# Moving the rank matmul and the expert weights' low halves in a gated cross-attention and mixture-of-experts block

### Which function is being tuned?

```python
# x: (4, 512, 512), ctx: (4, 512, 128)
kv  = ctx @ W_k.T + b_k
out = einsum('bij,bjd->bid', layernorm(x), kv)
sim = einsum('bid,bjd->bij', out, kv) * 512 ** -0.5
sim = (sim - mean(sim)) * rsqrt(var(sim) + 1e-6) * gamma + beta
x   = x + tanh(g_xattn) * softmax(sim)

h      = layernorm(x)                        # 2048 tokens
scores = softmax(h @ gate_weight.T)          # 8 experts
w, idx = top_k(scores, 2);  w = w / (sum(w) + 1e-20)
y = sum over the two: w * (silu(h @ w_gate[e].T) * (h @ w_up[e].T)) @ w_down[e].T     # width 352
y = y + (silu(h @ sw_gate.T) * (h @ sw_up.T)) @ sw_down.T                             # width 704
x = x + tanh(g_ffn) * y
```

### What does the change do?

ScalarE makes the high half straight from the loaded chunk (scaled and rounded in one pass) for every expert, not only for the last; the in-place scaling goes. VectorE makes the low half of every chunk (chunk times scale, minus the high half, in one pass), as it did for the last expert; GpSimd makes none. On TensorE the rank matmul goes from the middle of a pair step to its end; on VectorE `route_place(m)` goes into step `m + 1`, and the second gate of the shared layer moves ahead of the logits. On ScalarE the exponentials of the attention come later in the step, and on GpSimd the scatters come after the normalisation's work.

```diff
...
@@ -408,12 +407,6 @@
             pool.memset(fill, 0).then_inc(constants_made, 1)
             pool.wait_ge(constants_made, 10)
 
-            def eighth_low_half(i):
-
-                pool.wait_ge(eighth_high, i + 1)
-                w = wr[:, i // EIGHTHS, :, (i % EIGHTHS) * CHUNK:(i % EIGHTHS + 1) * CHUNK]
-                pool.tensor_tensor(w[:, 1, :], stage[:, i % STAGES, :], w[:, 0, :], ALU.subtract).then_inc(eighth_low, 1)
-
             def third_low_half(m, k):
 
                 U = THIRDS * m + k
@@ -459,29 +452,21 @@
                         in_=slot_entry[:, m, t, c, :], in_offset=None).then_inc(slots_scattered, 16)
 
             def step(m):
-                n, i = m + 1, EIGHTHS * m
+                n = m + 1
                 if m == 1:
 
                     pool.wait_ge(cleared, 48)
                 if m:
                     third_low_half(m - 1, 2)
+                root_x1(n)
+                tokens_low_half(n)
+                if m:
                     scatter(m - 1, 0)
-                eighth_low_half(i)
-                root_x1(n)
-                eighth_low_half(i + 1)
-                if m:
                     scatter(m - 1, 1)
-                tokens_low_half(n)
-                eighth_low_half(i + 2)
                 third_low_half(m, 0)
                 if n < NPAIR - 1:
                     root_sims(n + 1)
-                eighth_low_half(i + 3)
-                eighth_low_half(i + 4)
                 third_low_half(m, 1)
-                eighth_low_half(i + 5)
-                eighth_low_half(i + 6)
-                eighth_low_half(i + 7)
 
             root_sims(0)
             root_x1(0)
@@ -632,19 +617,10 @@
                             act.wait_ge(tokens_stored[t], 16 * NPAIR)
                             act.wait_ge(x1_stored[t], 16 * NPAIR)
                 high = wr[:, e, 0, u * CHUNK:(u + 1) * CHUNK]
-                if e == E - 1:
-                    act.activation(high, stage[:, i % STAGES, :], ACT.Copy, scale=WSCALE).then_inc(eighth_high, 1)
-                else:
-                    act.activation(stage[:, i % STAGES, :], stage[:, i % STAGES, :], ACT.Copy, scale=WSCALE)\
-                       .then_inc(eighth_scaled, 1)
-                    act.wait_ge(eighth_scaled, i + 1)
-                    act.activation(high, stage[:, i % STAGES, :], ACT.Copy).then_inc(eighth_high, 1)
+                act.activation(high, stage[:, i % STAGES, :], ACT.Copy, scale=WSCALE).then_inc(eighth_high, 1)
                 if i and i + 2 < EXPERT_CHUNKS:
 
-                    if i - 1 >= EXPERT_CHUNKS - EIGHTHS:
-                        act.wait_ge(last_low_made, i - (EXPERT_CHUNKS - EIGHTHS))
-                    else:
-                        act.wait_ge(eighth_low, i)
+                    act.wait_ge(eighth_low, i)
                     load_eighth(i + 2)
 
             def third_tanh(m, k):
@@ -699,12 +675,12 @@
                 split_eighth(i + 3)
                 third_tanh(m, 1)
                 split_eighth(i + 4)
-                if n + 1 < NPAIR:
-                    exp_sims(n + 1)
                 third_high(m, 1)
                 exp_router(m)
                 third_tanh(m, 2)
                 split_eighth(i + 5)
+                if n + 1 < NPAIR:
+                    exp_sims(n + 1)
                 third_high(m, 2)
                 split_eighth(i + 6)
                 split_eighth(i + 7)
@@ -825,13 +801,12 @@
                     dve.scalar_tensor_tensor(ws[0:HALF, 1, last:to], stage_s[0:HALF, c, last - at:SCHUNK], WSCALE,
                                              ws[0:HALF, 0, last:to], ALU.mult, ALU.subtract).then_inc(shared_low_made, 1)
 
-            def last_low(u):
-
-                i = EXPERT_CHUNKS - EIGHTHS + u
+            def weight_low(i):
+
                 dve.wait_ge(eighth_high, i + 1)
-                w = wr[:, E - 1, :, u * CHUNK:(u + 1) * CHUNK]
+                w = wr[:, i // EIGHTHS, :, (i % EIGHTHS) * CHUNK:(i % EIGHTHS + 1) * CHUNK]
                 dve.scalar_tensor_tensor(w[:, 1, :], stage[:, i % STAGES, :], WSCALE, w[:, 0, :],
-                                         ALU.mult, ALU.subtract).then_inc(last_low_made, 1)
+                                         ALU.mult, ALU.subtract).then_inc(eighth_low, 1)
 
             def third_gate(m, k):
 
@@ -1046,7 +1021,7 @@
                    .then_inc(tables_ready, 1)
 
             def step(m):
-                n, q = m + 1, m + 2
+                n, q, i = m + 1, m + 2, EIGHTHS * m
                 attention_add(n)
                 third_gate(m, 0)
                 if m == 0:
@@ -1054,10 +1029,14 @@
                 attention_var(n)
                 third_hidden(m, 0)
                 attention_norm(n)
+                weight_low(i)
                 if m == 0:
                     shared_low(5)
+                else:
+                    route_place(m - 1)
                 if q < NPAIR:
                     attention_x_stats(q)
+                weight_low(i + 1)
                 if m:
                     shared_out(m - 1, 0)
                 else:
@@ -1066,19 +1045,24 @@
                 if q < NPAIR:
                     attention_stats(q)
                     attention_scale()
+                weight_low(i + 2)
                 if m:
                     shared_out(m - 1, 1)
+                third_gate(m, 1)
                 if q < NPAIR:
                     attention_logits(q)
+                weight_low(i + 3)
+                third_hidden(m, 1)
                 route_choose(m)
-                third_gate(m, 1)
+                weight_low(i + 4)
                 if q < NPAIR:
                     attention_top(q)
-                third_hidden(m, 1)
-                route_place(m)
                 third_gate(m, 2)
+                weight_low(i + 5)
                 third_hidden(m, 2)
                 half_low_half(m)
+                weight_low(i + 6)
+                weight_low(i + 7)
 
             dve.memset(ws[HALF:P, 1, SHARED - H:SHARED], 0.0).then_inc(pad_cleared, 1)
             center(0)
@@ -1108,29 +1092,30 @@
             for m in range(NPAIR - 1):
                 step(m)
 
-            m = NPAIR - 1
+            m, i = NPAIR - 1, EIGHTHS * (NPAIR - 1)
+            route_place(m - 1)
             route_choose(m)
             route_place(m)
             third_gate(m, 0)
             third_hidden(m, 0)
-            last_low(0)
+            weight_low(i + 0)
             slot_tables()
             shared_out(m - 1, 0)
-            last_low(1)
+            weight_low(i + 1)
             shared_out(m - 1, 1)
             third_gate(m, 1)
-            last_low(2)
+            weight_low(i + 2)
             third_hidden(m, 1)
-            last_low(3)
+            weight_low(i + 3)
             third_gate(m, 2)
-            last_low(4)
+            weight_low(i + 4)
             third_hidden(m, 2)
             half_low_half(m)
-            last_low(5)
-            last_low(6)
+            weight_low(i + 5)
+            weight_low(i + 6)
             shared_out(m, 0)
-            last_low(7)
-            dve.wait_ge(last_low_made, EIGHTHS)
+            weight_low(i + 7)
+            dve.wait_ge(eighth_low, EXPERT_CHUNKS)
             dve.memset(act_hl[:, :, :, F:FP], 0.0).then_inc(pad_cleared, 1)
 
             def slot_tokens_out(s, r):
@@ -1312,11 +1297,11 @@
                 router_logits(m)
                 third_gate(m, 1)
                 third_up(m, 1)
-                router_ranks(m)
                 third_gate(m, 2)
                 third_up(m, 2)
                 if m + 3 < NPAIR:
                     sims(m + 3)
+                router_ranks(m)
 
             pe.wait_ge(constants_made, 10)
             pe.wait_ge(wk_loaded, 16)
@@ -1392,8 +1377,7 @@
             transpose_slot(0, 0)
 
             pe.wait_ge(tables_ready, 1)
-            pe.wait_ge(eighth_low, EXPERT_CHUNKS - EIGHTHS)
-            pe.wait_ge(last_low_made, EIGHTHS)
+            pe.wait_ge(eighth_low, EXPERT_CHUNKS)
 
             def slot_step(s, r):
                 U = SHARED_UNITS + s
```

More of the change, by code:

```diff
@@ L232, in flamingo_block @@
         tokens_normed, tokens_high, hidden_high = sem("tokens_normed"), sem("tokens_high"), sem("hidden_high")
-        eighth_scaled, eighth_high, shared_high_made = (
-            sem("eighth_scaled"), sem("eighth_high"), sem("shared_high_made"))
+        eighth_high, shared_high_made = sem("eighth_high"), sem("shared_high_made")
         half_copied = sem("half_copied")
         vector_order, fill_ready, router_split = sem("vector_order"), sem("fill_ready"), sem("router_split")
-        shared_low_made, last_low_made, kv_centred = sem("shared_low_made"), sem("last_low_made"), sem("kv_centred")
+        shared_low_made, kv_centred = sem("shared_low_made"), sem("kv_centred")
         sims_var_ready, sims_left, max_ready = sem("sims_var_ready"), sem("sims_left"), sem("max_ready")
```

### What does the profiler show before the change?

One profiled execution on the slowest core, in us unless ns is written; L12 is line 12 of the kernel. 1 busy time (PEld: TensorE's weight loads), 2 busy tenths in 40 slices (PEclk: granted clock), 3 DMA queues, 4 the chain that ended last, 5 costly groups with the idle time before them and its releaser, 6 DMA issues.

```text
span 570.5 us, 11470 instructions
## 1 busy us (share of the span) xinstructions
PE 486.2 (85%) x3474; PEld 318.0 (56%) x3475; DVE 341.3 (60%) x778; ACT 201.4 (35%) x393; POOL 312.8 (55%) x360
## 2 busy tenths in 40 slices
PE   4979395978959596886788999999999999999990
PEld 2437264756636464655464666666666666666650
DVE  2787779597885969787744444445444544444440
ACT  2666454755654574665241111111111111111110
POOL 1034566592946658394723456565656565656561
PEclk9979699897979799898799999999999999999996
DMA  8993649877697867769482355544544454455443
GB/s 277 413 305 121 198 118 76 274 76 238 116 166 197 157 206 69 209 103 225 72 155 84 68 78 89 92 75 77 89 92 74 79 88 90 74 81 90 87 74 37
DMA packets 56891, 75.38 MB, mean 132 GB/s; under 512 B 28000, under 2 KB 28256, under 8 KB 56352
## 3 DMA queue, kind: packets, MB, share of 16 engines
q1 hardware_dynamic: 37728, 36.19, 23.6%
q0 software_dynamic: 9920, 21.01, 21.3%
q10 hardware_dynamic: 9216, 17.83, 17.6%
HBM read 47.31 MB, written 23.50 MB: 124 GB/s over the span
## 4 chain that ended last, share of the span: by engine, by line
DMA 45%; DVE 25%; issue 9%; ACT 8%; SPq 4%; PE 4%; POOL 3%; POOLq 1%; ACTq 0%; DVEq 0%
DMA out<-rows,add_rows 26%; DMA stage<-wsrc 10%; DMA meta<-meta_d 5%; DVE rows L1158 4%; SPq L356 2%; DVE x_term L905 2%; DVE act_h L840 2%; ACT stage L638 2%; DMA x_d<-wr 2%; DVE wr L926 2%; DMA out<-rows 1%; DVE stats_x L947 1%; SPq L357 1%; ACT wr L581 1%; PE d_ps L1284 1%
## 5 line engine op out<-in xcount | busy, mean ns | idle before, releaser
L415 POOL TENSOR_TENSOR wr<-stage,wr 128x544 f16<-128x544 f32 x56 | 72.9, 1306 | 67.2 <-ACT wr L641 67.0
L539 POOL DMA_INDIRECT out<-rows,add_rows x39 | 62.6, 1605 | 67.6 <-DVE rows L1158 57.6
L1372 PE MATMUL d_ps<-wr,stage 128*128 x351 | 82.1, 379 | 1.0 <-DVE stage L877 1.0
L1355 PE MATMUL u_ps<-wr,slots_t 128*128 x468 | 82.6, 313 | 0.0
L1355 PE MATMUL g_ps<-wr,slots_t 128*128 x468 | 76.2, 313 | 1.7 <-DVE act_h L871 0.9
L1158 DVE TENSOR_SCALAR rows<-d_ps,meta,ffn_gate 128x512 f32<-128x512 f32 x39 | 31.6, 810 | 61.9 <-DMA out<-rows,add_rows 56.7
L1355 PEld LDWEIGHTS g_ps<-wr,slots_t 128*128 128x128 f16 x468 | 45.5, 98 | 31.3 <-issue 3.4
L1242 PE MATMUL u_ps<-ring,ws 128*128 128x256 f16 x480 | 59.0, 280 | 0.9 <-DVE act_h L854 0.9
L503 POOL DMA_INDIRECT ring<-hid_d,gather_rows x41 | 41.2, 1004 | 33.7 <-POOL gather_rows L499 31.3
L877 DVE COPY stage<-sim_ps 128x768 f16<-128x768 f16 x39 | 21.7, 557 | 60.6 <-PE sim_ps L1363 60.6
L1284 PE MATMUL d_ps<-ws,hid_t 128*128 128x512 f16 x240 | 55.2, 379 | 2.8 <-POOL hid_t L427 2.7
(11 more groups left out here) (189 smaller groups left out, 811.9 us busy)
## 6 DMA issues: line engine op xcount, KB each, us to landing
stage<-wsrc ACTq DMA_DIRECT2D x64, 272.0 KB, 4.4
wr<-ssrc SPq DMA_DIRECT2D x4, 1088.0 KB, 14.3
wr<-xT SPq DMA_DIRECT2D x4, 1024.0 KB, 15.7
wr<-x SPq DMA_DIRECT2D x8, 512.0 KB, 6.8
x_d<-wr SPq DMA_DIRECT2D x16, 256.0 KB, 3.2
rows<-x_d SPq DMA_DIRECT2D x16, 256.0 KB, 4.3
out<-rows SPq DMA_DIRECT2D x16, 256.0 KB, 7.7
hid_d<-wr SPq DMA_DIRECT2D x9, 256.0 KB, 6.1
```

Source lines behind the costliest of these rows:

```text
L415: pool.tensor_tensor(w[:, 1, :], stage[:, i % STAGES, :], w[:, 0, :], ALU.subtract).then_inc(eighth_low, 1)
L539: pool.indirect_dma_start(out=out, out_offset=bass.IndirectOffsetOnAxis(add_rows[:, 1 - r:2 - r], 0), in_=rows[:, 1 - r, :], in_offset=Non ...
L1355: mm = pe.matmul(ps[:, 0:F], xs[:, a, c, :], w[:, b, at + c * F:at + (c + 1) * F], start=(c == 0 and i == 0), stop=(c == HC - 1 and i == 2))
L1372: mm = pe.matmul(d_ps[:, p, :], act_t[:, p, a, c, :], w[:, b, DOWN + c * H:DOWN + (c + 1) * H], start=(c == 0 and i == 0), stop=(c == FC - ...
```

### How long did it take before?

| | |
|---|---|
| median of three runs | 571.12 us |
| the profiled execution | 572.24 us, span 570.5 us |
| TensorE busy | 486.2 us (85%) |
| VectorE busy | 341.3 us (60%) |
| ScalarE busy | 201.4 us (35%) |
| GpSimd busy | 312.8 us (55%) |
| low halves on GpSimd (L415) | 56 of 1306 ns, 72.9 us |
| scaling (L638) and high halves (L641) on ScalarE | 56 of 649 ns and 56 of 657 ns |
| TensorE idle before the rank matmul (L1231) | 49.1 us in 8 waits |
| chain that ended last | DMA 45%, VectorE 25%, issue 9%, ScalarE 8%, TensorE 4%, GpSimd 3% |

### What was predicted before the run?

VectorE's ordered work was taken to bound the pair steps; about 5 us freed and 5.2 us added cancel, leaving 2.5 us of idle time gained over six steps, 15 us. Forecast 556 us, range 543 to 568.

### What happened to the run time?

New time over old: 1.0122, so slower.

The changed kernel takes 579.24 us (median of four runs, 577.6 to 580.17) against 572.11 us for the kernel before in the same series: a ratio of 1.0122, 95% interval 1.008 to 1.0164. It is slower by about 1.2%, where about 3% faster was forecast.

A forecast was written before the change was run, and what follows sets the result against it.

The forecast's parts named there:

- The expert tiles are untouched: Change acts in seven pair steps of about 33 us each; their loss or gain reaches the end nearly whole.
- VectorE's ordered work sets the pace of a step: In a pair step VectorE is busy 26.60 of 32.60 us, so its ordered work was taken to set the pace.
- VectorE's time is partly not its own: VectorE operations of 3.56 and 1.18 us end with GpSimd's work; moving eight low halves frees about 5 us per step.
- Eight passes of 0.65 us each on VectorE: Low halves added to VectorE in each pair step, 544 elements each: 5.2 us a step, leaving busy time even.
- The gain is 2.5 us of VectorE's idle time a step: From 6 us idle per step: earlier tanh, placing not waiting for exponentials; 15 us over six steps, none for the first.
- Moving the rank matmul frees TensorE, not VectorE: TensorE idles 6.36 us before this matmul, waiting for VectorE; moving it was called worth little by itself.
- The load that ends a step: Load at the end of a pair step, claimed to stay at 2.86 us.
- The strongest way to the other side: ScalarE's splits wait for VectorE's low halves; if only 3 us of stalls go, steps grow about 2 us: 585 us.

### Why was the prediction wrong?

The main cause of the slower time is a part of the change that the forecast did not price: the slot placing went into the next pair step, and GpSimd's scatters of the slots, four small indirect writes of 128 rows of 8 bytes, went with it from the start of a step to its middle. There they are in flight together with the stores of tokens and outputs and the loads of weight chunks, and these become slow. The weight split alone took 551.1 us; with nothing else changed than the scatters moved to mid-step it took 581.1 us (0.963 and 1.010 of the kernel before). On the chain that ended last, the five steps from the second to the sixth held no weight load in the first of these two, and 78 us of weight loads in the second. The changed kernel, 579.2 us, took 563.2 us with the scatters back at the start of a step, one pair later (1.012 and 0.978).

Point by point:

- *The expert tiles are untouched, and what the steps lose or gain reaches the end.* Right. The first tile starts 7.2 us later, the span ends 6.9 us later.
- *VectorE's ordered work sets the pace of a step.* Right only in part. On the chain of the kernel before, weight loads made 43 of the 164 us of five steps.
- *VectorE's time is partly not its own, and taking eight low halves off GpSimd frees about 5 us a step.* Right in kind, and too small. The operation on two elements that took 3.56 us while GpSimd ran one operation after the other takes 0.17 us. The Trainium skill, "SBUF — State Buffer", section "SBUF: two separate sides", says that some VectorE operations share a port pair with GpSimd, which the one that comes first holds for a whole instruction while the other waits; the trace agrees that the operation is held up, 3.56 us against 0.17, here over several GpSimd instructions in a row.
- *Eight passes of 0.65 us each on VectorE, busy time comes out even.* Nearly right for the pass, which took 0.72 us in the mean in these steps. But a step's busy time fell from 26.6 to 24.4 us with 5.7 us of passes in it, so about 8 us were freed, not 5.
- *The gain is 2.5 us of VectorE's idle time a step, 15 us in all.* Right for the weight split, and too small: alone it shortens a step from 32.85 to 29.19 us and the kernel by 22 us, to 551.1 us, and VectorE's idle time in five steps falls from 33 to 17 us. In the changed kernel that idle time rose to 44 us.
- *Moving the rank matmul frees TensorE, not VectorE, and is worth little by itself.* This is the step that failed. The move was taken as one matmul and one wait of TensorE, and priced at nothing. But it moves the placing and with it the scatters. This half of the change alone gave 589.6 us, 3.1% slower than before; with the scatters put at the start of a step, one pair later, the same move gave 565.2 us, 1.4% faster than before.
- *The load that ends a step stays at 2.86 us.* Wrong, and already as a reading of the kernel before: on the chain of its five steps such loads took 2.7 to 11.3 us, 43 us together. In the changed kernel they took 3.2 to 11.1 us, 64 us together.
- *The strongest way to the other side: loads and tanh queue behind VectorE's order, 585 us.* The time was close by luck. ScalarE does wait for VectorE's low halves before a tanh, 10.9 us in five steps of the changed kernel, but it waits 8.6 us with the weight split alone, which is 22 us faster than the kernel before. What VectorE's order costs is in one place, and the other way round: at the turn from the seventh step to the last pair the placing stands behind two low halves that wait for weight chunks, and TensorE idles 11.8 us before the last router logits. This is the second cause: with those two low halves put behind the placing the changed kernel took 565.0 us. In the other steps VectorE's order is not what costs: with the weight split alone VectorE waited 4.2 us for chunks in the stretch from 110 to 245 us, with the same order and the scatters in mid-step 23.1 us.

The two causes overlap: both repairs together gave 560.6 us, where each alone gave 563.2 and 565.0. Against the weight split alone about 1% remains (0.973 of the kernel before against 0.963): in the traces 3 us in five steps (29.86 us each against 29.19, although the first of the five holds no scatters) and 4 us at the turn (62.3 us against 58.2). No run took that rest apart.

VectorE's wait of 2.7 us a step for the attention variance's root, behind the scatters in GpSimd's order, looked like a cause and is none: with the root moved ahead of the scatters the kernel took 577.6 us, and the wait returned as a longer wait for chunks.

### What carries over to other kernels?

When a change moves where a result is ready, look at every transfer that hangs on that result, however small, and at what is in flight at its new time; an engine's free time says nothing about whether the DMA engines are free. A wait that goes away without a gain, as the one for the root did, points to a later event that sets the pace: follow the chain to it before the next edit. Test the parts of a mixed change apart: one half here was worth 22 us, and the other took all of it away and 7 us more.

### What was not expected of the hardware?

Four indirect writes of 128 rows of 8 bytes (4 KB in all) a step cost 1 us a step at its start (28.20 us without, 29.19 with), where they slowed the token transposes from 2.9 to 5.3 us to 6.6 to 10.4, and 5.8 us in mid-step among stores and loads (34.01). Two of them there cost 0.2 us (28.44). After the four, the DMA engines stood at a share of 0.8 to 1.1 while moving 53 to 83 GB/s for 9 us; with the scatters at the step's start, the stores and loads of mid-step ran at up to 396 GB/s.

What holds the other transfers is not shown: the trace records 128 packets of the scatters' queue in a step where 512 rows were written. The Trainium skill, "DMA: Bandwidth & Descriptors", section "Issuing engines are not separate DMA queues", says that transfers from all issuing engines run on the same 16 DMA engines and interleave; the runs agree, GpSimd's writes slow down transfers that other engines issued (a 256 KB store took 3.9 to 6.5 us without them and 7.6 to 13.1 us with four in mid-step). The same page, section "Specifications", says that transfers under 512 bytes are done as read-modify-write; no run here varied the size of a row.
